# A cross-attention and feed-forward kernel on one core: the order of the attention's operations is rewritten on five engines

### What is the reference?

```python
def rmsnorm(x, g): return x * rsqrt(mean(x*x, -1) + 1e-5) * g
q = rmsnorm((layernorm(x) @ Wq).heads, gq)
k = rmsnorm((ctx @ Wk).heads, gk);  v = (ctx @ Wv).heads
out = softmax(q k^T / sqrt(128)) @ v
x = x + out.reshape(...) @ Wo
x = x + ffn_int8(layernorm(x))      # two rounded matmuls with a GELU between
```

### What was edited?

The same operations are put into another order on every engine. On PE, T stands behind K or N and no longer ahead of K, N comes in places ahead of S, C's halves may stand apart, O's four blocks are spread over steps 1 and 2, V's two heads stand at the end of step 2 and in step 3, and N and S of items 2 and 3 are done within the step that projects them (or the one after). Some probabilities are transposed a step later, so one more step (NI, 3) drains the loop. On SP and POOL the query weights are now loaded and split ahead of the output weights. Helpers that did both heads now do one head a call. The diff, cut to its core:

```diff
@@ SP weights
             if b == 1:
-                wait(sp, s_wa, 4 * it - skipped)
+                if not (last or skipped):
+                    wait(sp, s_wa, 2 if first_of(it, 0) else 4 * it)
+                    sp.dma_start(a4, wq_v[:, :, after, :]).then_inc(d_a, 16)
+            if b == (0 if skipped else 2) and not first_of(it, 0):
+                wait(sp, s_wa, 4 * it if last else 4 * it + 2 - 2 * skipped)
                 sp.dma_start(a2, wo_v[:, before, :, :]).then_inc(d_a, 16)
-            if b == 2:
-                if not last:
-                    wait(sp, s_wa, 4 * it + 2)
-                    sp.dma_start(a4, wq_v[:, :, after, :]).then_inc(d_a, 16)
+            if b == 2 and not skipped:
                 wait(sp, v_wm, it + 1)
@@ POOL
         def split_wo(it):
...
+            wait(pool, d_a, 16 * (2 * it + 2 - fewer))
+            wait(pool, p_y, 4 * (it - 1))
...
         def split_wq(it):
...
+            wait(pool, p_q, G * it + G)
...
         def step(it, b):
...
+            if b == 0:
+                if new:
+                    q_squares(it, 0)
+                    q_squares(it, 1)
+                    k_squares(it, 0, 0)
+            if b == 1:
+                if one:
+                    k_squares(it, 0, 1)
+                if not (first_of(it, 0) or first_of(it, NI)):
+                    split_wv(it)
+                if new:
+                    k_squares(it, 1, 0)
+                    k_squares(it, 1, 1)
+            if b == 2:
+                if not (first_of(it, NI - 1) or first_of(it, NI)):
+                    split_wq(it)
+                if new:
+                    k_squares(it, 2, 0)
+                    k_squares(it, 2, 1)
+                if not (first_of(it, 0) or first_of(it, NI)):
+                    split_wo(it)
+                if lives(it, b, -1):
+                    k_squares(it, 3, 0)
+            if b == 3:
+                if new:
+                    k_squares(it, 3, 1)
+                if not (first_of(it, NI - 1) or first_of(it, NI)):
+                    split_wk(it)
+            for half in range(2):
+                if first_of(it, half * NG):
+                    split_ctx(half, b)
```

More of the change, by code:

```diff
@@ L90, in run @@
     step(NI, 2)
+    step(NI, 3)
 def lives(it, b, lag):
@@ L336, in step @@
         def step(it, b):
[L337 to L346, removed]
+            new, one = (lives(it, b, lag) for lag in (0, 1))
+            if b == 0:
[3 more added lines that the diff above has]
+                    k_squares(it, 0, 0)
@@ L351, in step @@
                 split_wo(it)
[L352 to L361, removed]
+            if first_of(it, NI - 1) and b == 3:
+                for n in range(2):
+                    pool.wait_ge(v_wred, n + 1)
+                    pool.partition_all_reduce(shared.wall[:, n:n + 1], wred[:, n:n + 1], P,
+                                              bass.bass_isa.ReduceOp.max).then_inc(shared.s_wall, 1)
@@ new lines, in k_projection @@
+        def k_projection(it, b, h):
+            t = it * NB + b
+            if h == 0:
+                if b == 0:
+                    pe.wait_ge(s_wb, 2 if isinstance(it, int) and it == 0 else 4 * it)
+                pe.wait_ge(s_ct, 2 * NB * (it // NG) + 2 * b + 2)
+            wait(pe, a_ln, G * t + (h + 1 - G))
+            n = 0
+            for k in range(CT):
+                for st, mo in PRODUCTS:
+                    ins = pe.matmul(kps[h][:, 0:SK], WK[st][:, k, h * DH:(h + 1) * DH],
+                                    CTXT[mo][:, b, k, :], start=(n == 0), stop=(n == 3 * CT - 1))
+                    n += 1
+            ins.then_inc(p_k, 1)
@@ L671, in step @@
                     rows.root(act, 0)
-        run(act, step)
-        o_high(NI - 1)
+        run(act, step, (1,))
+        for h in range(G):
+            o_high(NI - 1, h)
         finish_w1(act, shared, 1)
@@ L808, in step @@
             t = it * NB + b
-            new, one, two = lives(it, b, 0), lives(it, b, 1), lives(it, b, 2)
-            if two:
-                prob_low(t - 2, (b - 2) % NB, 0)
-            if one:
-                score_max(it if b else it - 1, t - 1, (b - 1) % NB)
-            if b == 3 and not first_of(it, 0):
-                o_low(it - 1)
-            if b == 0 and new:
-                for h in range(G):
-                    q_low(it, h)
-            if new:
-                k_low(t, b)
+            new, one, two, three = (lives(it, b, lag) for lag in (0, 1, 2, 3))
@@ new lines, in step @@
+            if b == 0:
+                if three:
+                    prob_low(t - 3, 1, 1)
+                if two:
+                    normalise(t - 2, 2, 0)
+                    normalise(t - 2, 2, 1)
+                if one:
+                    score_max(t - 1, 3, 0)
+                    score_max(t - 1, 3, 1)
+                    exponent_bias(it - 1, t - 1, 3)
+                if lives(it, b, 4):
+                    prob_ctx_low(t - 4, 0)
+                if new:
+                    q_low(it, 0)
+                    k_low(t, 0, 0)
+                    q_low(it, 1)
+                if two:
+                    prob_low(t - 2, 2, 0)
+                if one:
+                    sum_reciprocal(t - 1, 3)
@@ L824, in step @@
                 split_ctx_t(b + 1)
-            if one:
-                normalise(t - 1, (b - 1) % NB)
-            if two:
-                prob_low(t - 2, (b - 2) % NB, 1)
-            if lives(it, b, 3):
-                prob_ctx_low(t - 3, (b - 3) % NB)
-            if b == 1 and new:
-                chunk_max(it)
             if first_of(it, NG - 1) or first_of(it, NG) and b == 0:
@@ L863, in step @@
                 rows.norms(dve, link, 0)
-        run(dve, step, PEELED)
-        o_low(NI - 1)
+        run(dve, step, (1,) + PEELED)
+        for h in range(G):
+            o_low(NI - 1, h)
         rows.factors(dve, link, 0)
```

589 lines of the change are left out of this document (408 added, 181 removed).

### Where does the old version spend its time?

One profiled execution on the slowest core, in us unless ns is written; L12 is line 12 of the kernel. 1 busy time (PEld: TensorE's weight loads), 2 busy tenths in 40 slices (PEclk: granted clock), 3 DMA queues, 4 the chain that ended last, 5 costly groups with the idle time before them and its releaser, 6 DMA issues. The chain is left out here.

```text
span 842.9 us, 15724 instructions
## 1 busy us (share of the span) xinstructions
PE 733.1 (87%) x4573; PEld 664.2 (79%) x4580; DVE 579.8 (69%) x1180; ACT 532.7 (63%) x1171; POOL 463.2 (55%) x477
## 2 busy tenths in 40 slices
PE   2849999999999999998999999999999898753996
PEld 2749898989898989897898989898989898641442
DVE  7576757575757575786666666757575757689894
ACT  2536757575767676664666676767576757637773
POOL 2667666666666666576966666666665654413000
PEclk9969999999999999999999999999999999987898
DMA  5241111111111111221303020202020217015001
GB/s 161 63 127 46 63 38 62 37 62 37 62 37 62 37 62 56 68 80 51 118 11 100 0 99 0 93 7 80 20 76 24 68 32 289 36 58 205 12 26 51
DMA packets 34855, 55.19 MB, mean 65 GB/s; under 512 B 2264, under 2 KB 23696, under 8 KB 34704
## 3 DMA queue, kind: packets, MB, share of 16 engines
q1 hardware_dynamic: 34832, 54.92, 19.5%
HBM read 53.08 MB, written 1.84 MB: 65 GB/s over the span
## 5 line engine op out<-in xcount | busy, mean ns | idle before, releaser
L288 POOL TENSOR_SCALAR KSQ_hi<-ksq 128x376 fp32r<-128x376 f32 x128 | 65.6, 512 | 170.1 <-ACT ksq L592 170.0
L411 PE MATMUL kps<-CTXT,WK 128*128 128x376 f32 x768 | 148.8, 343 | 0.2 <-DVE CTXT L714 0.2
L602 ACT ACTIVATE kr<-kps,eps 112x376 f32<-112x376 f32 x128 | 73.6, 576 | 107.8 <-PE kps L432 106.3
L411 PEld LDWEIGHTS kps<-CTXT,WK 128*128 128x128 f32 x768 | 135.2, 193 | 1.3 <-DVE CTXT L714 0.5
L290 POOL TENSOR_TENSOR KSQ_lo<-ksq,KSQ_hi 128x376 fp32r<-128x376 f32 x128 | 130.0, 1016 | 10.7
L453 PE MATMUL cps<-PT_hi,CTX_hi 125*128 125x224 f32 x384 | 110.4, 287 | 1.4 <-DVE PC_lo L791 1.4
L440 PE MATMUL tps<-ident,prob 112*125 112x112 f32 x384 | 65.9, 281 | 48.8 <-DVE PT_lo L785 41.1
L440 PEld LDWEIGHTS tps<-ident,prob 112*125 112x125 f32 x384 | 57.4, 190 | 63.1 <-DVE prob L779 57.4
L779 DVE TENSOR_SCALAR prob<-prob,small 112x375 f32<-112x375 f32 x128 | 104.9, 859 | 2.2
L453 PE MATMUL cps<-PT_lo,CTX_hi 125*128 125x224 f32 x384 | 105.6, 275 | 0.0
L453 PE MATMUL cps<-PT_hi,CTX_lo 125*128 125x224 f32 x384 | 105.4, 275 | 0.0
(11 more groups left out here) (162 smaller groups left out, 1781.0 us busy)
## 6 DMA issues: line engine op xcount, KB each, us to landing
raw_a<-in_wq SPq DMA_DIRECT2D x16, 512.0 KB, 3.4
wst<-in_w SPq DMA_DIRECT2D x16, 512.0 KB, 4.9
raw_a<-in_wo SPq DMA_DIRECT2D x16, 512.0 KB, 4.1
W<-in_w SPq DMA_DIRECT2D x16, 512.0 KB, 8.3
raw_b<-in_wk SPq DMA_DIRECT2D x16, 256.0 KB, 5.0
raw_b<-in_wv SPq DMA_DIRECT2D x16, 256.0 KB, 2.8
raw_ct<-in_ctx_t SPq DMA_DIRECT2D x8, 376.0 KB, 3.8
raw_c<-in_ctx_r SPq DMA_DIRECT2D x8, 375.0 KB
```

Of the source, the lines that this page charges most:

```text
L288: pool.tensor_scalar(hi, raw, 1.0, 0.0, ALU.mult, ALU.add).then_inc(sem_, 1)
L411: ins = pe.matmul(kps[h][:, 0:SK], WK[st][:, k, h * DH:(h + 1) * DH], CTXT[mo][:, b, k, :], start=(n == 0), stop=(n == 3 * CT - 1))
L602: act.activation(kr[0:SQ, h, :], kps[h][0:SQ, 0:SK], ACT.Ln, bias=eps[0:SQ, :], scale=1.0 / DH)\
```

### How long did it take before?

| what | us |
|---|---|
| median of 3 runs | 845.52 (844.69 to 845.56) |
| span of the profiled execution, first to last instruction | 842.9 |
| PE busy in that span | 733.1 (87%) |
| DVE, ACT, POOL busy | 579.8, 532.7, 463.2 |

### What happened to the run time?

Change in run time: -2.6%.

| | median us (lowest to highest) | runs |
|---|---|---|
| before | 845.11 (839.27 to 845.56) | 4 |
| after | 821.87 (818.36 to 823.76) | 4 |

The ratio is 0.974, 95% interval [0.9695, 0.9785]: the change makes the kernel faster by 2.6%. The prediction was 818, range 805 to 836. The profiled execution of after took 818.36 with a span of 816.6, so 1.8 lie around the span, not the 2.6 that I had taken.

A forecast was written before the change was run, and what follows sets the result against it. PE's order was taken to bound the loop, with 3.13 us idle a period. Gains of 32.2 (loop) and 3.8 (iterations 7 and 8), less 1.3 (end) and 6.3 (start), made 28.4, giving 818 us, range 805 to 836.

The forecast's parts named there:

- The floor of PE's issue: Loop: PE's operations end to end without a hole take 39.70 us a period, where before took 42.83.
- the reached period: Loop: the new order was taken to reach 39.9 us a period, gaining 32.2 over 11 periods.
- Where the 3.13 come from: Loop: PE idles 3.13 us a period at each step's first T, waiting for prob_low queued behind normalise; K waits too.
- The tight chains: Loop: three dependency chains, S11 to N20, N21 to K31, K31 to N3'1, fit with margins 0.1, 0.26, 0.75 us.
- The first rival: Loop: Nm00 is caught under WQ's low part on POOL, costing 0.8 to 1 us a period; 828 us, chance 20%.
- The rival that ends slower: Loop: normalise caught by both long low parts on POOL, period 42.8 to 43.0; 849 to 852 us, chance 10%.
- The end: Last iteration to last squares: 1.8 us gained, 3.1 lost to late operations, net 1.3 lost; bounds gain 1.8, loss 5.
- The start: Iterations 0 and 1: 4 us lost behind the context split's load, 2.3 in iteration 1; loss 6.3, bounds 0 and 10.
- Iterations 7 and 8: Second half's context loaded and split: 87.8 us instead of 91.60, 3.8 gained; bounds 4 and 12 of delay.
- The sum: Whole kernel: 28.4 us off the span of 842.9, giving 814.5, and 817.1 with the 2.6 around it.

The follow-up runs named there:

- nm_late: The changed kernel with the first normalise (Nm00) put behind chunk_max on DVE, so it starts under WQ's low part on POOL; 823.82 us, period 39.72.
- swap: The kernel before, with prob_low of the second head taken ahead of normalise on DVE, PE's order untouched; 860.75 us, ratio 1.0207.
- end_two: The changed kernel with C1b ahead of O of iteration 14 on PE and rows.norms behind the last prob_ctx_low; 816.35 us.
- start: The changed kernel with a score_max, an exponent bias and a K low part moved ahead of DVE's context split in iteration 0; 819.04 us.
- sp_order: The changed kernel with SP issuing the weight loads ahead of the row-wise context load, and the transposed context load ahead too; 815.06 us.
- t_short: The kernel before with T put behind K, O and V left whole, and POOL's loop weight splits cut to 128 columns; 790.70 us, period 39.88.
- context: The changed kernel with weight loads issued first on SP and the context splits moved to places where POOL and DVE wait anyway; 808.32 us.

### Why was the prediction right, point by point?

- **The floor of PE's issue** (39.70) and the reached period (39.9): right. All ten normal periods are 39.59, without a hole; the floor was 0.11 high. By starts in one period of after (194.15 to 233.74) K and C take 0.51 less than priced from one step of before, S and N 0.47 more, the rest 0.07 less.
- **Where the 3.13 come from.** The step says that T, ahead of K, waits for `prob_low` behind `normalise`, and adds that the multiplications are slow because POOL splits WO. Both are shown, but the weights were the other way round from the emphasis: T's place alone gives 0.86, the long splits alone 1.83, both 2.95. Had the change only moved T, my sum (11 times 2.93) would have been 22.8 us too good in the loop (11 times 0.86 is 9.5).
- **The tight chains** (margins 0.1, 0.26, 0.75): they held in all ten periods; no wait of PE is listed from 114.98 to 312.91. Nm00 ended 2.5 us later in the period (23.1 behind Q for 20.6) and that cost 0.13 a period, so the margin behind it was larger than the 0.1 that I gave N20.
- **The first rival** (Nm00 caught, 828): didn't come in, and would have cost 1.3 instead of 9 to 11 (nm_late). The rival that ends slower rests on the same lock; swap shows that the lock can indeed make such a change slower, on the old order.
- **The end** (1.3 lost; measured 4.2, and 0.4 in the feed-forward block): the order came out as forecast, the prices did not. The 3.1 were put down to the last C's low part and V behind `rows.norms`. They do stand behind it, but they don't wait for it: DVE is through at 711.85, and the high part on ACT, late from PE, ends at 711.89:

```profile
711.35 0.54 ACT L724 ACTIVATE PC_hi<-cps 128x448 fp32r<-128x448 f32 x1 [3.11 <-PE cps L470]
...
711.93 0.62 DVE L981 TENSOR_TENSOR PC_lo<-cps,PC_hi 128x448 fp32r<-128x448 f32 x1
```

ACT's wait for C1b, which the sum gave no price, is the one whose cost the rows show: T30 waited 5.07, and the low clock behind it took 1.9 more in the next C alone. Undoing both gave 5.5 back (end_two, with a clock of 0.93); no run separates the wait, the norms and the clock.
- **The start** (6.3 lost; measured 5.4): the total was near, the split was not. Iteration 0 lost 1.9 instead of 4, iteration 1 lost 3.5 instead of 2.3. In iteration 0 the stalls are the forecast ones (the bias behind the context split, in start worth 3.7), and with them undone it is 2.0 shorter than in before, a gain that the sum did not have. I also didn't see that the fourth transposed load waits on SP behind a row-wise load that POOL holds up (8.17 at 61.00; sp_order took 4.7 from this iteration). In iteration 1 PE's longest waits are 2.33 for Q's squares (2.7 forecast), 1.10 for K's low part and 0.39 for WK (0.5 forecast); a clock of 0.96 over 41.44, 1.7 us, had no term.
- **Iterations 7 and 8** (87.8; measured 86.1), and 9, which I counted as a normal period, 4.7 too long. Its rows on PE and SP:

```profile
405.41 2.33 PE L428 MATMUL kps<-CTXT,WK 128*128 128x376 f32 x12 [1.27 <-POOL WK L292]
...
411.47 0.26 PE L485 MATMUL xps<-ones,QSQ_hi 128*112 128x2 f32 x1 [1.40 <-POOL QSQ_lo L292]
...
396.51 0.29 SPq L223 DMA_DIRECT2D raw_c<-in_ctx_r  x1
396.85 0.49 SPq L251 DMA_DIRECT2D raw_b<-in_wk  x1
```

K00 waits for WK, whose load went out behind a context load that POOL's split had held up, and QN waits for the squares behind the next split. These 2.7 us and a clock of 0.96 over the 44.32 of the window, 1.8 us, make most of the 4.7. So the three gained 4.0 where the sum had 3.8 and 2.9.
- **The sum**: 26.3 for 28.4, and 23.2 by the medians. The errors of the end with the feed-forward block (3.3) and of iterations 7 to 9 (2.7) were partly paid by the period (3.0) and the start (0.9). The mechanism of the loop was right; that the one-off stretches cancelled to within 2.1 is luck. The clock had no term in any of them.

### What carries over to other kernels?

When a queue waits, ask what made the operation ahead of it slow before moving the queue: here about two thirds of what the two causes gave was DVE running under POOL's splits, and a reorder that only changed who waits (swap) ended inside the longest of them. Lay the loop and the one-off stretches out separately, DMA queue included: the loop came out to 0.3 us a period, while loads that were issued behind a wait for another engine's buffer cost PE waits of 1.3 to 8.2 us. A pattern of two orders by two loads, read as periods, separates such causes where times of whole runs do not.

### What did the runs show of the hardware that I had not expected?

**Which DVE operations POOL holds.** Beside WO's split the multiplication on SBUF is caught (2.03, 3.06, 3.65 for a pair that takes 0.74 in t_short), and so are a product of three columns in SBUF (4.46 under 7.13) and the low part of a context split (2.44 at 365.00 of after, 0.94 in six of the other seven). `prob_low`, which reads PSUM, takes 0.49 whether POOL splits (219.77 in the earlier trace rows) or not, and `chunk_max`, a reduction of 1024 columns from SBUF, takes 1.20 under the low part at 254.30. The Trainium skill's page "SBUF — State Buffer" (section "SBUF: two separate sides") says that the shared pair is taken by DVE operations in a 2-port mode, or with two SBUF inputs against a POOL operation that reads SBUF, by whoever starts first and for the whole instruction; these rows agree with the list if the multiplications run in such a mode, which no row says directly. The end of the wait doesn't quite agree: the 4.46 ends at 708.91, and the next product (L1189, two SBUF inputs) takes its usual 0.17 from 708.94, while POOL's record runs from 704.35 to 711.48; POOL's spans are rough.

**A wait costs its clock too.** In iteration 8 S waits 2.07 for K's low part; these are the windows of that wait and of what follows:

```profile
366.45:368.52 2.07, 0.01 (x1) 0.00 (x0) 2.07 (x4) 0.75 (x2) 1.99 (x3) 0.97 0.14 28
368.52:371.89 3.37, 3.37 (x11) 3.24 (x12) 0.94 (x3) 0.81 (x3) 2.21 (x3) 0.51 0.74 203
```

For 3.37 us behind the wait the granted clock is 0.51, near the lower level (1.2 GHz), which loses 3.37 times 0.49, 1.65 us, on top of the 2.07. The waits of 1.04 in the loop of before left it at 1.00, and so did the 1.16 of iteration 7 of after (1.00 from 312.91 to 354.50) and the 0.87 of iteration 8 (1.00 from 371.89 to 399.02); the "low clock behind each" in the expectation of context doesn't hold for these two. The PE waits listed in iteration 8, 2.07 and 0.87, are 2.9 of its 4.9 over a normal period; the rest is mostly this.
